# Ten identity products on TensorE ahead of three stretches of a four-layer kernel

## The edit

A new step `keep_on(n)` takes a bank of ring RB and has TensorE write into it n products of the identity with the identity repeated four times (128 x 512, float32). Nothing reads the bank. It stands in three places: four products after the four `cond2` steps and before `f0_up`; four after the maximum of the eighth of the twelve gate-times-up tiles (they wait for that VectorE instruction); two just before the `t_up` step of the first tile in layer 1's routed ffn, behind the turn of the second tile in TensorE's order. Besides its own wait, each waits until its bank's last reader is done.

```diff
+        def keep_on(n, *after):
+            at = step("keep_on", n=n, after=after, pb=RB.take())
+            at["mm"] = tick("keep_on")
+            RB.give(at["pb"], at["mm"])
...
         mx, mu, mg, mg2, mo = sm(4), sm(12), sm(12), sm(12), sm(12)
+        keep_on(4)
         at = step("f0_magic")
...
             def f3():
                 at = step("p3", G=G, mx=mo[:, 3 * n + m:3 * n + m + 1], prev=u["t"])
                 at["t"] = sig["o"] = tick("f0_vec")
+                if (n, m) == nms[7]:
+                    keep_on(4, at["t"])
...
                 def t1():
+                    if L == 0 and h == 0 and i == 0:
+                        keep_on(2)
                     at = step("t_up", L=L, h=h, i=i, x=u["x"], ready=u["t"], wt=u["wt"], copy=u["copy"], pa=RA.take(),
...
+                elif kind == "keep_on":
+                    over(at["pb"])
+                    for s in at["after"]:
+                        w.wait_ge(*s)
+                    for _ in range(at["n"]):
+                        m = e.matmul(v4(at["pb"].ap), ident, bc_mid(ident, 4), start=True, stop=True)
+                    m.then_inc(at["mm"][0], 1)
```

## The program it belongs to

```python
# layer 0, after attention: y is the second conditioning step's output
x = x + _L0_ffn_ref(_L0_cond2_ref(x, cond_8, ...), w_gate, w_up, w_down)
def act_qdq(v):                       # one scale for the whole tensor
    qmax = 2.0 ** 15 - 1.0
    scale = maximum(max(abs(v)) / qmax, 1e-12)
    return clip(round(v / scale), -qmax - 1.0, qmax) * scale
...
# layer 1: y is the output of a mixture layer (cond2); x takes the routed sum
x = x + sum over the two best experts e of gate[e] * (W2[e] @ act(W1[e] @ y + b1[e]) + b2[e])
```

## Baseline

| what | value |
|---|---|
| median of three runs | 1420.98 us |
| the profiled execution's own time | 1420.72 us |
| span of that execution in the profile | 1418.9 us |
| mean granted TensorE clock | 0.965 |
| PE busy | 1242.1 us (88%) |
| DVE busy | 868.3 us (61%) |
| ACT busy | 676.2 us (48%) |
| POOL busy | 278.5 us (20%) |

### Its profile

The page is one execution under the profiler, slowest core; times in us unless marked ns, Lnnn a source line. Parts: engine busy times, 40 slices in busy tenths (PEclk is TensorE's granted clock), DMA queues, the critical chain, the costliest instruction groups (busy, mean ns, idle before and its releaser), DMA issues.

```text
span 1418.9 us, 26398 instructions
## 1 busy us (share of the span) xinstructions
PE 1242.1 (88%) x9301; PEld 963.7 (68%) x9301; DVE 868.3 (61%) x1844; ACT 676.2 (48%) x1358; POOL 278.5 (20%) x486
## 2 busy tenths in 40 slices
PE   4889970487999989998888999899999998998989
PEld 2455630155888879887777888589888754456877
DVE  3878668756456566757776555566554566664242
ACT  1556758535444334444444444234434375565553
POOL 1799400000002323330000004044220111100000
PEclk9999985699999999999999999999999999999999
DMA  8000010131050313112205200132120000000000
GB/s 309 1 2 2 2 74 0 42 158 60 1 201 10 114 39 101 55 31 112 96 1 213 89 1 31 43 103 74 33 94 2 1 2 1 1 1 1 0 15 15
DMA packets 42606, 75.71 MB, mean 53 GB/s; under 512 B 3816, under 2 KB 33520, under 8 KB 41584
## 3 DMA queue, kind: packets, MB, share of 16 engines
q1 hardware_dynamic: 38384, 65.62, 12.7%
q0 software_dynamic: 4096, 8.40, 2.0%
HBM read 59.72 MB, written 14.29 MB: 52 GB/s over the span
## 4 chain that ended last, share of the span: by engine, by line
PE 69%; DVE 16%; ACT 7%; issue 5%; POOL 2%; DVEq 1%; DMA 1%; SPq 0%; ACTq 0%; POOLq 0%
PE bank L1641 7%; PE bank L1630 7%; PE bank L1626 6%; PE bank L1685 5%; PE bank L1617 3%; PE bank L1419 3%; PE bank L1695 3%; PE bank L1485 3%; PE bank L1424 2%; PE bank L1426 2%; PE bank L1425 2%; PE bank L1610 2%; PE bank L1612 2%; PE bank L1611 2%; PE bank L1535 2%
## 5 line engine op out<-in xcount | busy, mean ns | idle before, releaser
L1878 ACT ACTIVATE SC<-bank 128x512 f32<-128x512 f32 x192 | 114.1, 596 | 216.2 <-PE bank L1626 125.7
L1965 DVE SCALAR_TENSOR_TENSOR SC<-bank,SM,SC 128x512 f32<-128x512 f32 x128 | 95.9, 749 | 127.5 <-PE bank L1630 114.0
L1641 PE MATMUL bank<-A,SC 128*128 x1024 | 136.8, 277 | 6.3 <-DVE SC L1965 5.4
L1630 PE MATMUL bank<-X,SC 128*128 128x128 f32 x1024 | 136.6, 276 | 5.9 <-DVE SC L2242 5.6
L1626 PE MATMUL bank<-X,SC 128*128 128x128 f32 x1024 | 135.5, 275 | 3.5 <-ACT SC L1862 3.5
L1626 PEld LDWEIGHTS bank<-X,SC 128*128 128x128 f32 x1024 | 126.2, 192 | 14.9 <-issue 9.7
L1641 PEld LDWEIGHTS bank<-A,SC 128*128 128x128 f32 x1024 | 125.5, 192 | 15.3 <-issue 14.5
L1630 PEld LDWEIGHTS bank<-X,SC 128*128 128x128 f32 x1024 | 124.6, 192 | 8.0 <-DVE SC L2242 7.8
L1685 PE MATMUL bank<-A 128*128 128x128 f32 x736 | 100.2, 280 | 11.1 <-DVE A L2392 5.5
L1778 ACT ACTIVATE A<-bank,SM 128x128 f32<-128x128 f32 x256 | 73.6, 383 | 66.2 <-DVE SM L2061 65.9
L1685 PEld LDWEIGHTS bank<-A 128*128 128x128 f32 x736 | 90.0, 193 | 16.0 <-ACT A L1903 8.5
(11 more groups left out here) (317 smaller groups left out, 2613.8 us busy)
## 6 DMA issues: line engine op xcount, KB each, us to landing
A<-in_moe SPq DMA_DIRECT2D x36, 768.0 KB, 9.9
A<-xs SPq DMA_DIRECT2D x20, 256.0 KB, 3.4
ys<-A SPq DMA_DIRECT2D x20, 256.0 KB, 2.4
BW<-in_l1f SPq DMA_DIRECT2D x2, 2048.0 KB, 7.5
BW<-in_l2f SPq DMA_DIRECT2D x1, 3456.0 KB, 12.0
BW<-in_l1c SPq DMA_DIRECT2D x1, 3072.0 KB, 17.1
BW<-in_l3f SPq DMA_DIRECT2D x1, 2816.0 KB, 9.7
A<-in_l1c SPq DMA_DIRECT2D x1, 2560.0 KB, 8.6
```

The lines of the kernel that those rows point to most:

```text
L1630: m = e.matmul(at["pu"].ap[:, cut(q)], wx[:, cut(4 + q)], x, start=True, stop=True)
L1641: m = e.matmul(o, at["h"].ap[:, cut(q)], W[:, bass.ds(r + (1024 + 128 * q), 128)], start=k == 0 and q == 0, stop=k == 1 and q == 3)
L1878: e.activation(at["h"].ap, at["pg"].ap, ACT.Gelu_apprx_tanh).then_inc(at["gelu"][0], 1)
L1965: return e.scalar_tensor_tensor(out=o, in0=a, scalar=s, in1=b, op0=o1, op1=o2)
```

## Forecast, written ahead of the run

Layer 0's up and down products were taken as bound by TensorE, both blocks starting at half clock. Gains of 2.8, 2.5 and 0.5 us less a 2.0 us cost gave -3.8 us, or 1417.2 us, range 1414.8 to 1419.8.

## Timing with the edit

Change in run time: -0.25%.

With the ten products the kernel takes 1418.59 us (median of 16 runs, 1416.26 to 1421.43) against 1421.74 us for the kernel before (16 runs, 1418.17 to 1427.73). The two medians differ by 3.15 us; the recorded ratio of the two sets of runs is 0.9975, 95% interval 0.9966 to 0.9984, which is 3.6 us less. It is not the quotient of the medians, here and in the experiments. The profiled execution has a span of 1416.7 us against 1418.9, and the mean granted clock is 0.970 against 0.965. Each kernel has one trace, and traces of kernels that do the same work up to there already differ at about 181 us, by up to 1.4 us: what a stage gains is therefore the change of the lead across it.

The account below looks back on a forecast made before the run.

Parts of the forecast that it names:

- The up block: Layer 0's ffn, up products: four extra products in TensorE's idle time keep the clock full, giving 2.8 us.
- The down block: Layer 0's ffn, down products: they run at 2.4 GHz after the extra products and give 2.5 us.
- The second group: Four products ahead of the down products: even with the clock rising 5.6 us on, done near 265.2, just before them.
- The two products at the routed tile: Ahead of the first tile's product and the router's: they end near 498 and push both back about 2 us.
- Half a microsecond: A little after the last two products: a low clock may be shortened, credited 0.5 us.
- The sum: Whole kernel: -2.8 - 2.5 + 2.0 - 0.5 = -3.8 us, giving 1417.2 us.
- the strongest way to the other side: Second four fail; last two cost 2.2, another clock drop some 2 us: 1422.8 us; within 0.2% 0.30, slower 0.04.

## Review

### Why the prediction came out right in its total and where its steps missed

The kernel went from 1421.74 to 1418.59 us. That is 3.15 us between the medians and 3.6 us by the ratio of the runs (0.9975, interval 0.9966 to 0.9984); the forecast was 3.8 us. The main cause is TensorE's clock at the start of two blocks that TensorE bounds. With the granted clock at 1.00 instead of 0.50 there, the 24 up and gate products of the first ffn took 20.84 us instead of 23.62, and the 12 down products 10.9 instead of 12.9. With the extra products cut to 8 columns, and every step, wait and bank left as it was, the blocks took 23.75 and 13.1 us again, and the kernel took 1426.01 us against 1423.03. With only the second of the three groups in the kernel, the four products ahead of the down block, the down products took 10.9 us; with the same four issued 5.6 us earlier, so that TensorE stood idle for 6.6 us behind them and the clock had fallen again (0.55 in 264 to 266), the down products took 13.07 us: what helps is the clock when the block starts, not the extra products.

Point by point, with the first group for the four products ahead of the up block, the second for the four ahead of the down block, and the lead for how much earlier than the kernel before a trace reaches the same instruction:

- The up block (24 up and gate products) was said to give 2.8 us, as half of the 5.6 us that it spent at 1.2 GHz. It gave 2.78. The extra products fitted into TensorE's idle time and left 0.73 us of it. The Trainium skill, in "TensorE: Matmul & The Clock Gate", section "HAM oscillation — how this bites in real kernels", also charges half of the throttled time; by that rule this trace agrees.
- The down block (12 products) was said to give 2.5 us, half of 5.0. It gave 1.97. This is the first mis-sized term. At the full clock TensorE outruns VectorE: the third chunk's product needs a PSUM bank whose reader on VectorE started only at 267.74, as eleven scalings ahead of it kept that engine busy from 263.00 until then, and TensorE could go on only at 268.48. The first two chunks took 5.65 us instead of the 5.2 that 12 passes of 0.43 us make. The half clock had hidden this: in the kernel before that reader waited 0.35 us for TensorE.
- The second group was said to lift the clock in time, even were the rise to come as late as 5.6 us after its start. It did. It started at 256.25, and a PEclk of 0.86 in 260 to 262 puts the rise at 260.56, 4.3 us on; it ended 0.75 us ahead of the down products.
- The two products at the routed tile were said to push the first tile's product and the router's behind it back by about 2 us, on account of a bank that VectorE still reads. They did: 2.2 us, of which 0.42 us is the wait for that reader.
- Half a microsecond was credited for a shorter low clock behind the tile. In the trace 1.5 us came back, since the clock did not fall at all there. So this term was too small by 1.0 us in that trace, and what brought it is open. With only those two products in the kernel the clock fell there nearly as before (0.57 in 508 to 512), about 0.3 us came back and the kernel took 1426.73 us against 1423.03. With the first two groups and without those two products the clock fell too (0.83 in 500 to 504 and 0.74 in 504 to 508). That kernel took 1418.57 us against 1423.03 (ratio 0.9977), which cannot be told from the whole change's 0.9975: no net worth of the two products is shown.
- The sum took the gain of a block as kept to the end. This step failed. In the profiled execution the lead was 4.6 us at the end of the first ffn and 3.3 at the first routed tile, with a new low clock (0.62 in 336 to 340, where the kernel before has 1.00 at the same work) between them. At the end of the kernel it was 2.2 us. That the times of all runs still came out near the forecast is in part luck: low-clock stretches further on, for which the sum had no term, can take or give several microseconds. With the first group alone the lead was 3.2 us at the end of the ffn and -0.5 at the end of the kernel, and the time was that of the kernel before (ratio 0.9999, interval 0.9985 to 1.0013). With the second group alone 2.0 us were gained at the block and the ratio was 0.9996 (0.9983 to 1.0009). The two together had 4.9 us at the end of the ffn and a ratio of 0.9977 (0.9962 to 0.9993): more than the two ratios alone add up to, though their intervals are too wide to prove it.

So the strongest way to the other side that the prediction named, later idle stretches that make the clock fall anew, is real. It was given 2 us; it cost 3.7 us with the first group alone, and 4.4 in one attention stretch in the kernel with only the two products at the tile. What decides where those stretches fall is not settled. In layer 3's attention that kernel and the kernel before had the same 1.76 us of idle time ahead of the same product; the kernel before ran on at 1.00 and the other had 0.53, 0.50 and 0.69 in the next 12 us. The Trainium skill, page "TensorE: Matmul & The Clock Gate", section "What's actually happening", says that the monitor's window is free-running and does not start with the kernel. By that rule a shift of some microseconds can decide whether an idle stretch counts; the runs here agree with it, and none tests it by itself, since a kernel that only shifts the work in time was not run. That the pair keeps its gain for a reason other than where its stretches happen to fall was not tested either, as each kernel has one trace.

### What to carry to other kernels

Idle time of a few microseconds ahead of a block that TensorE bounds can cost half of what the block then spends at the low clock: 2.8 us here for 5.6 at 1.2 GHz. Wide products that nobody reads, placed in that idle time and ending right before the block (0.73 and 0.75 us ahead of it here), win it back; placed in front of work that is already ready, they cost their full length and the wait for their bank (2.2 us here for two). Read such a gain from its stage in the trace and expect the total to differ by several microseconds, because every later idle stretch meets the clock anew: try the groups together and apart, and keep those whose total stands.

### What the runs showed of the hardware that was not expected

- Products of 8 columns did not keep the clock up: eight passes in 0.96 us, then 3.38 us of idle time, and the clock was at 0.55 in 184 to 188 and the next block took 23.75 us. Whether many narrow products that fill the idle time would do was not run.
- The clock can be low for long in a stage in which TensorE always has work. In the kernel with the tile's products alone TensorE was busy for all of 1136 to 1148, and the clock was at 0.53, 0.50 and 0.69. A 32 x 512 attention product took 971 ns on average there, against 640 in the kernel before.
- Once fallen, the clock came back 5.6 and 5.0 us after the work resumed in the kernel before, and 4.3 us after it under the four products ahead of the down block in the whole change. With these four products alone in the kernel it was 4.9 us (0.88 in 264 to 266, after a start at 259.60), and with them issued earlier 3.4 (0.65 in 256 to 258, after a start at 254.00).
